# Dividing linked VectorE and GpSimd chains into single steps, with a new order of all steps, in a kernel of eight transformer stages

### What is the reference?

```python
def _layernorm(x, axis=-1, eps=1e-05):
    m = jnp.mean(x, axis=axis, keepdims=True)
    v = jnp.var(x, axis=axis, keepdims=True)
    return (x - m) / jnp.sqrt(v + eps)
...
def fake_quant_nvfp4(x, global_scale):
    sh = x.shape
    xb = x.reshape(sh[:-1] + (sh[-1] // BLOCK, BLOCK))
    amax = jnp.max(jnp.abs(xb), axis=-1, keepdims=True)
    sc = jnp.clip(amax / FP4_MAX * global_scale, 0.0, FP8_MAX)
    sc8 = sc.astype(jnp.float8_e4m3fn).astype(jnp.float32)
    dq = sc8 / global_scale
    safe_dq = jnp.where(dq == 0.0, 1.0, dq)
    a = jnp.clip(jnp.abs(xb) / safe_dq, 0.0, FP4_MAX)
    q = jnp.sign(xb) * _FP4_VALS[jnp.digitize(a, _FP4_MIDS)]
    return (q * dq).reshape(sh)
...
gate_out = nvfp4_linear(x, gate_w, s_in[0])
up_out = nvfp4_linear(x, up_w, s_in[0])
hidden = jax.nn.silu(gate_out) * up_out
return nvfp4_linear(hidden, down_w, s_in_down[0])
...
def _rms(x, w):
    return x * jax.lax.rsqrt(jnp.mean(x * x, axis=-1, keepdims=True) + EPS) * w
...
q = q * c + _rot_half(q) * sn
k = k * c + _rot_half(k) * sn
...
topv, topi = jax.lax.top_k(probs, K)
topv = topv / jnp.sum(topv, axis=-1, keepdims=True)
comb = jnp.sum(jax.nn.one_hot(topi, E, dtype=x.dtype) * topv[..., None], axis=-2)
for e in range(E):
    h = jax.nn.silu(x @ wg[e]) * (x @ wu[e])
    out = out + comb[..., e:e + 1] * (h @ wd[e])
```

### What was edited?

The linked chains of quantisation, of the weights' scales, of both norms, of the router's choice and the blend of its shares, of the attention sums, and of the rotary product and sum become parts of the list of their own. A step waits, as before, for the step ahead of it, now by its number in a common semaphore `piece` (GpSimd's rotary product: `rope_scaled`). The list grows by these steps; `PLACES` is new for all steps, and `FILL` has other counts at other steps. The quantised values of the two halves' inputs have columns of their own. The arithmetic is the same.

```diff
 
     def normed(slot, l, w, h):
         at(slot, "square", l, w, h)
+        at(slot + 0.001, "mean_square", l, w, h)
         at(slot + 0, "rsqrt", l, w, h)
         at(slot + 0.49, "scale", l, w, h)
         at(slot + 1.23, "features", l, w, h)
...
         at(slot + 0.55, "rope", l, g, h, j)
+        at(slot + 0.551, "rope_sum", l, g, h, j)
         at(slot + 1.22, "high", l, g, h, j)
...
+    def levels3(t, tensor, pieces):
+
+        for k in range(pieces):
+            us(t + 0.00001 * k, "levels3", tensor, k)
+
     def layer_norm(t, s, h):
         us(t, "ln_stats", s, h)
+        us(t + 0.001, "ln_mean", s, h)
         us(t + 0.11, "ln_rsqrt", s, h)
...
     def nvfp4_ffn(t, h):
         layer_norm(t, 3, h)
-        us(t + 1.65, "quantise_input3", h)
+        levels3(t + 1.65, h, INPUT_LEVELS)
+        us(t + 1.651, "quantise_input3", h)
         us(t + 7.7, "input3", h)
...
+         "levels3": "piece", "scaling3": "piece", "ln_stats": "piece", "square": "piece", "sums": "piece",
+         "top_values": "piece", "top_places": "piece", "top_numbers": "piece", "top_hot": "piece", "shares": "piece",
+         "shared": "piece", "blend": "piece",
...
 FILL = {
-    ("context_rows", 0, 0): 1, ("ln_features", 2, 1): 8, ("input3", 1): 15, ("maxima", 4, 0): 19, ("features", 0, 0, 0): 5,
-    ("features", 0, 1, 0): 5, ("features", 2, 1, 1): 11, ("features", 3, 0, 1): 7, ("project", 3, 0, 1, 0): 6,
-    ("project", 3, 1, 2, 1): 5, ("features", 3, 1, 2): 6, ("turn_x3",): 4, ("turn_probs3",): 5, ("turn_xn3",): 10,
+    ("context_rows", 0, 0): 4, ("turn2", 0, 0): 5, ("input3", 1): 11, ("maxima", 4, 0): 9, ("features", 0, 0, 0): 3,
+    ("features", 0, 1, 0): 12, ("features", 2, 1, 1): 13, ("features", 3, 0, 1): 7, ("project", 3, 0, 1, 0): 2,
+    ("project", 3, 0, 2, 1): 5, ("project", 3, 1, 1, 0): 1, ("features", 3, 1, 2): 4, ("route", 3, 2): 2, ("turn_probs3",): 4,
 }
...
-                    to_c, to_s, angle = rotary(rot_c, slot, l, h, j), rotary(rot_s, slot, l, h, j), angles(h, j, 1)
+                    to_s = rotary(rot_s, slot, l, h, j)
                     pool.wait_ge(rotated, number("rotate", *key))
-                    link(pool.tensor_tensor(to_s, to_s, angle, ALU.mult))
-                    pool.tensor_tensor(to_c, to_c, to_s, ALU.add).then_inc(rope_done, 1)
+                    pool.tensor_tensor(to_s, to_s, angles(h, j, 1), ALU.mult).then_inc(rope_scaled, 1)
+                elif part == "rope_sum":
+                    l, g, h, j = key
+                    slot = rope_slot(*key)
+                    to_c = rotary(rot_c, slot, l, h, j)
+                    pool.wait_ge(rope_scaled, number("rope", *key))
+                    pool.tensor_tensor(to_c, to_c, rotary(rot_s, slot, l, h, j), ALU.add).then_inc(rope_done, 1)
...
-                link(ins)
+                ins.then_inc(piece, 1)
+
+            def layer_mean(s, h):
+                dve.wait_ge(piece, number("ln_stats", s, h))
                 for t in half_tiles(h):
                     ins = nc.vector.bn_aggr(mean_var[:, t, :], stats[:, t, :])
                 ins.then_inc(ln_stats, 1)
...
-            def binades_of(src, g, cols):
+            def levels3(tensor, k):
+                if tensor < HALVES:
+                    src = half(xn, tensor).rearrange("p t (n b) -> p (t n) b", b=BLOCK)
+                    g, cols = 3, slice(tensor * HS, (tensor + 1) * HS)
+                else:
+                    t = tensor - HALVES
+                    src, g, cols = blocks_of(hid[:, t % TPH, :]), 4, hidden_cols3(t)
                 am, s8, magic, rq = (value_scales3(i, cols, by_block=True) for i in range(4))
                 values, round_by = nvt_values[:, 0, cols], nvt_values[:, 1, cols]
-                link(nc.vector.tensor_reduce(am, src, AX.X, ALU.max, apply_absolute_value=True))
-                link(nc.vector.tensor_scalar(am, am, 1.0 / 6.0, gscale[:, g:g + 1], ALU.mult, ALU.mult))
-                link(nc.vector.tensor_scalar(am, am, 448.0, None, ALU.min))
-                link(nc.vector.tensor_scalar(magic.bitcast(U32), am.bitcast(U32), 0x7F800000, None, ALU.bitwise_and))
-                link(nc.vector.tensor_scalar(magic, magic, 2.0 ** -6, 1.5 * 2.0 ** 20, ALU.max, ALU.mult))
-                link(nc.vector.tensor_tensor(s8, am, magic, ALU.add))
-                link(nc.vector.tensor_tensor(s8, s8, magic, ALU.subtract))
-                link(nc.vector.tensor_scalar(rq, s8, grec[:, g:g + 1], 1e-30, ALU.mult, ALU.max))
-                link(nc.vector.reciprocal(rq, rq))
-                link(nc.vector.tensor_scalar(rq, rq, 1.0 + 2.0 ** -22, None, ALU.mult))
-                link(nc.vector.tensor_tensor(blocks_of(values), src, value_scales3(3, cols), ALU.mult))
-                link(nc.vector.tensor_scalar(values, values, 6.0, -6.0, ALU.min, ALU.max))
-                link(nc.vector.tensor_scalar(round_by.bitcast(U32), values.bitcast(U32), 0x7F800000, None, ALU.bitwise_and))
+                if k > 0:
+                    dve.wait_ge(piece, number("levels3", tensor, k - 1))
+                elif tensor < HALVES:
+                    dve.wait_ge(xn_ready, number("ln_norm", 3, tensor))
+                    dve.wait_ge(rounded, number("round_weights3", 2))
+                else:
+                    dve.wait_ge(hid_done, number("hidden3", t))
+                    dve.wait_ge(rounded, number("round_hidden3", t - TPH) if t == TPH else number("round_weights3", 2))
+                    if t > TPH:
+                        dve.wait_ge(quantised, number("quantise_hidden3", t - TPH))
+                if k == 0:
+                    ins = nc.vector.tensor_reduce(am, src, AX.X, ALU.max, apply_absolute_value=True)
+                elif k == 1:
+                    ins = nc.vector.tensor_scalar(am, am, 1.0 / 6.0, gscale[:, g:g + 1], ALU.mult, ALU.mult)
+                elif k == 2:
+                    ins = nc.vector.tensor_scalar(am, am, 448.0, None, ALU.min)
+                elif k == 3:
+                    ins = nc.vector.tensor_scalar(magic.bitcast(U32), am.bitcast(U32), 0x7F800000, None, ALU.bitwise_and)
+                elif k == 4:
+                    ins = nc.vector.tensor_scalar(magic, magic, 2.0 ** -6, 1.5 * 2.0 ** 20, ALU.max, ALU.mult)
+                elif k == 5:
+                    ins = nc.vector.tensor_tensor(s8, am, magic, ALU.add)
+                elif k == 6:
+                    ins = nc.vector.tensor_tensor(s8, s8, magic, ALU.subtract)
+                elif k == 7:
+                    ins = nc.vector.tensor_scalar(rq, s8, grec[:, g:g + 1], 1e-30, ALU.mult, ALU.max)
+                elif k == 8:
+                    ins = nc.vector.reciprocal(rq, rq)
+                elif k == 9:
+                    ins = nc.vector.tensor_scalar(rq, rq, 1.0 + 2.0 ** -22, None, ALU.mult)
+                elif k == 10:
+                    ins = nc.vector.tensor_tensor(blocks_of(values), src, value_scales3(3, cols), ALU.mult)
+                elif k == 11:
+                    ins = nc.vector.tensor_scalar(values, values, 6.0, -6.0, ALU.min, ALU.max)
+                elif k == 12:
+                    ins = nc.vector.tensor_scalar(round_by.bitcast(U32), values.bitcast(U32), 0x7F800000, None, ALU.bitwise_and)
+                elif k == 13:
+                    ins = binade3(round_by)
+                elif k == 14:
+                    ins = nc.vector.tensor_tensor(blocks_of(values), blocks_of(values), blocks_of(round_by), ALU.add)
+                else:
+                    ins = nc.vector.tensor_tensor(blocks_of(values), blocks_of(values), blocks_of(round_by), ALU.subtract)
+                ins.then_inc(piece, 1)
+            def binade3(round_by):
                 return nc.vector.tensor_scalar(round_by, round_by, 1.0, 1.5 * 2.0 ** 22, ALU.max, ALU.mult)
-            def quantise(to, src, g, cols):
-                link(binades_of(src, g, cols))
-                values, round_by = (blocks_of(nvt_values[:, i, cols]) for i in range(2))
-                link(nc.vector.tensor_tensor(values, values, round_by, ALU.add))
-                link(nc.vector.tensor_tensor(values, values, round_by, ALU.subtract))
-                nc.vector.tensor_tensor(blocks_of(to), values, value_scales3(1, cols), ALU.mult).then_inc(quantised, 1)
...
             def quantise_input3(h):
-                dve.wait_ge(xn_ready, number("ln_norm", 3, h))
-
-                dve.wait_ge(rounded, number("round_weights3", 2))
-                quantise(xq_bf[:, h, :], half(xn, h).rearrange("p t (n b) -> p (t n) b", b=BLOCK), 3, input_cols3)
+                cols = slice(h * HS, (h + 1) * HS)
+                dve.wait_ge(piece, number("levels3", h, INPUT_LEVELS - 1))
+                nc.vector.tensor_tensor(blocks_of(xq_bf[:, h, :]), blocks_of(nvt_values[:, 0, cols]), value_scales3(1, cols),
+                                        ALU.mult).then_inc(quantised, 1)
...
-            def choose(l, h):
...
+            def choose(part, l, h):
+
```

(201 more changed lines are left out.)

237 lines of the change are left out of this document (104 added, 133 removed), and 178 rows, old and new, of the table PLACES.

### What did one profiled run look like?

How to read it: one execution, slowest core, us unless ns; L and a number is a source line. 1 busy time by engine, 2 the same in 40 slices (tenths; PEclk the granted TensorE clock), 3 DMA queues, 4 the chain that set the end, 5 groups by cost and what they waited for, 6 DMA issues and landing times. The chain is left out here.

```text
span 700.2 us, 16045 instructions; the slowest of 8 cores (698.1 to 700.2 us)
## 1 busy us (share of the span) xinstructions
PE 620.5 (89%) x5871; PEld 527.6 (75%) x5871; DVE 520.7 (74%) x1432; ACT 337.7 (48%) x741; POOL 276.7 (40%) x387
## 2 busy tenths in 40 slices
PE   3998798477888898999999999999999999799888
PEld 2887675246867787788899878889988879466678
DVE  5557696877998798878579998776999735783542
ACT  2233545132565646765436687653467434273321
POOL 6612481221585316656103576730247420451000
PEclk9999999799999999999999999999999999999998
DMA  7400000002061000000051010002301003700310
GB/s 198 135 1 1 0 2 1 0 0 99 1 168 45 27 1 15 15 2 32 2 153 42 15 29 1 3 31 80 104 28 29 1 32 113 249 1 2 119 63 5
DMA packets 13286, 32.31 MB, mean 46 GB/s; under 512 B 2917, under 2 KB 6143, under 8 KB 13082
## 3 DMA queue, kind: packets, MB, share of 16 engines
q1 hardware_dynamic: 13210, 31.28, 14.7%
HBM read 31.21 MB, written 0.07 MB: 45 GB/s over the span
## 5 line engine op out<-in xcount | busy, mean ns | idle before, releaser
L1975 ACT ACTIVATE probs_block<-psum 128x512 f32<-128x512 f32 x136 | 78.5, 599 | 62.6 <-PE psum L1606 52.2
L2498 DVE TENSOR_REDUCE negmax<-psum 128x2 f32<-128x1024 f32 (+3 forms) x104 | 87.1, 847 | 15.7 <-PE psum L1579 6.6
L1239 POOL TENSOR_TENSOR q_shift<-ident,negmax 64x256 fp32r<-64x256 f32 x104 | 66.8, 642 | 75.5 <-issue 42.7
L1226 POOL TENSOR_TENSOR rot_sin<-rot_sin,rope 128x256 f32<-128x256 f32 x80 | 63.1, 788 | 66.2 <-DVE rot_sin L2471 65.0
L1631 PEld LDWEIGHTS psum<-v_ones,probs_block 128*64 128x64 f32 x2176 | 67.4, 138 | 10.3 <-issue 6.5
L1631 PE MATMUL psum<-v_ones,probs_block 128*64 128x65 f32 x2176 | 73.6, 224 | 1.2 <-ACT probs_block L1975 0.7
L1227 POOL TENSOR_TENSOR rot_cos<-rot_cos,rot_sin 128x256 f32<-128x256 f32 (+1 forms) x88 | 65.1, 740 | 6.9
L2486 DVE TENSOR_TENSOR q_parts<-rot_cos,q_parts 64x256 fp32r<-64x256 f32 (+1 forms) x112 | 58.6, 523 | 9.1 <-ACT q_parts L1967 7.0
L1599 PE MATMUL psum<-q_parts,k_high 128*128 128x512 f32 x136 | 60.0, 441 | 2.5 <-ACT probs_block L1975 1.5
L1569 PE MATMUL psum<-k_high,q_parts 128*128 128x512 f32 (+3 forms) x208 | 54.2, 343 | 8.3 <-DVE negmax L2498 5.7
L1606 PE MATMUL psum<-q_shift,k_low 128*128 128x512 f32 x136 | 57.4, 422 | 3.2 <-POOL q_shift L1239 3.2
(11 more groups left out here) (385 smaller groups left out, 1570.9 us busy)
## 6 DMA issues: line engine op xcount, KB each, us to landing
stream<-in_expert_w SPq DMA_DIRECT2D x32, 384.0 KB, 3.6
stream<-in_expert_w SPq DMA_DIRECT2D x8, 768.0 KB, 6.6
aw<-in_attn_w SPq DMA_DIRECT2D x16, 224.0 KB, 2.6
wo_sb<-in_wo SPq DMA_DIRECT2D x4, 512.0 KB, 4.4
rope<-in_rope SPq DMA_DIRECT2D x1, 1024.0 KB, 6.3
nv_space<-in_nvw SPq DMA_DIRECT2D x1, 768.0 KB, 10.8
work<-in_l1wq SPq DMA_DIRECT2D x1, 512.0 KB
work<-in_l1wk SPq DMA_DIRECT2D x1, 512.0 KB
```

Of the source, the lines that this page charges most:

```text
L1226: link(pool.tensor_tensor(to_s, to_s, angle, ALU.mult))
L1239: ins = pool.tensor_tensor(q_shift[HD:P, g, :, cols], ident[mine, mine].unsqueeze(1).broadcast_to([HD, HPG, HD]), negmax[mine, i % 3, :].u ...
L1975: nc.scalar.activation(probs_block[:, b % PBUFS, :], bank[2 + b % SBUFS], ACT.Exp).then_inc(block_exp, 1)
L2498: nc.vector.tensor_reduce(negmax[:, i % 3, 2 * pair:2 * pair + 2], scores, AX.X, ALU.max, negate=True).then_inc(max_done, 1)
```

### What were the times without the change?

| | |
|---|---|
| time, median of 3 runs | 699.85 us |
| time of the profiled execution | 702.24 us |
| its span, slowest core | 700.2 us |
| granted TensorE clock of the cores | 0.969 to 0.980 |

### What happened to the run time?

Change in run time: +0.38%.

The changed kernel takes 703.69 us (median of 13 runs) against 699.85 us; the ratio is 1.0038, with a 95% interval of 1.0026 to 1.0051. The profiled execution took 704.18 us. Single executions that ran at 710 to 757 us count in the medians but are left out of every ratio and of what is said of the cores over several executions.

The account below looks back on a forecast made before the run. TensorE was taken to bound most of the run, with the gain to come from its waits: 0.5 + 1 + 3.5 + 1 = 6 us off 699.85 us gave about 694 us, range 683 to 704 us.

Parts of the forecast that it names:

- What the order itself was said to gain, 6 us: Whole run: small gaps 0.5, opening 1, waits for x and quantised values 3.5, row maxima 1, together 6 us off 699.85 us.
- Small gaps between the pieces, 0.5 us: VectorE's 0.03 us between steps and GpSimd's 6.9 us before 88 rotary sums: filling them gives at most 0.5 us.
- The opening, where the statistics of x go ahead of the masks, 1 us: Opening, where TensorE waited 10.7 us for x: statistics ahead of the masks, the longer taking 0.70 us, save about 1 us.
- The waits for x and for quantised values, 3.5 us: TensorE's remaining waits, 3.1 us for x and 7.6 us for quantised hidden values: a third comes back, 3.5 us.
- The waits for row maxima, 1 us less: Attention and expert stages, where TensorE waits 5.7 us for row maxima: a new order of all steps may take 1 us off.
- the way to a slower kernel that the prediction named, later row maxima: 150 to 600 us: delayed row maxima or rotary sums cost 8 us, about 706 us; slower by over 0.3% had 0.17.

### Why was the prediction wrong?

**The main cause.** The new order of steps moved TensorE's waits, and its spare matmuls no longer stood ahead of them: there are 82 where there were 107, and some stand behind a wait instead of in front. Near waits of 1.4 to 3.1 us the granted clock fell to 0.50 for some us of full work. With 69 spare matmuls added, most of them ahead of those waits, and nothing else changed the kernel took 695.33 us (ratio to the kernel before 0.993, 0.9909 to 0.9951, from three executions) instead of 703.69 us (1.0038): 1.1%, about 7.6 us, and the cores' mean clocks, 0.953 to 0.968 in the changed kernel, were 0.985 to 0.988. The Trainium skill, "TensorE: Matmul & The Clock Gate", section "HAM oscillation — how this bites in real kernels", describes waits that let the clock gate close, so that the next work starts at half rate. The trace agrees on the half rate and not on its start: after a wait of 1.5 us ahead of the first expert's product the slowest core does nine products 0.12 us apart, and only then do they start 0.21 us apart.

**The step that failed** was to take the idle time that the new order removes, a sum of 6 us, straight off the time, with TensorE's clock left as it was. The diff showed the table of spare matmuls with fewer of them at other steps, two of the three groups of the last attention gone, and the page before showed the clock lowest in the slice where, but for the opening, TensorE was least busy (4 tenths; the clock is 0.83 between 110 and 150 us). The sum had no term for that. Its size is the 1.1% above, less the 0.2% that more spare matmuls bring the old order too, so about 6 us (an estimate from the two). Of one place it was measured by itself: taking 15 of the last attention's spare matmuls out of the kernel before cost 0.42% (702.32 us), and putting them back in the changed kernel returned about 0.25% (701.36 us).

**What the order itself was said to gain, 6 us.** On cores with the same mean clock it does: with more spare matmuls in either order, a core at a clock of 0.988 spans 694.9 us in the old order and 688.4 us in the new (medians), one at 0.985 spans 695.8 and 689.8 us. Of the time, which goes by the slowest core, less arrives: 699.59 us (ratio 0.998) in the old order and 695.33 us (0.993) in the new, 0.5% or 3.5 us apart, as the spans of one execution lie 3.2 us apart in the old order and 5.1 us in the new. With the spare matmuls as they are in the change none of it arrived. That the sum comes near the 6 to 6.5 us is in part luck, as its terms missed both ways.

**Small gaps between the pieces, 0.5 us.** Right within what was measured: with the divided steps in the old order the kernel took 699.20 us, ratio 0.9985 (0.9974 to 0.9997), about 1 us. The division is harmless, and by itself nearly worthless.

**The opening, where the statistics of x go ahead of the masks, 1 us.** With more spare matmuls in either order, the new one is 1.3 us ahead at 62 us on the slowest cores and 1.7 us by the median of eight. Not only the masks made room: TensorE now begins on the context's values after 6.5 us instead of waiting 10.7 us for x.

**The waits for x and for quantised values, 3.5 us.** Undersized: between 123 and 170 us the lead of the new order grows from 0.8 to 6.2 us on the slowest cores (from 1.5 to 6.8 us by the median of eight); about 1 us of the 5.4 on the slowest cores is the clock's, which stood lower in the old order there (0.82 against 0.89).

**The waits for row maxima, 1 us less.** Wrong: they rose, from 5.7 to 8.3 us in the change, and to 9.4 us, against 5.4 us in the old order, when both orders had more spare matmuls. From 170 to 645 us the new order there lost 0.8 us of its lead. So the way to a slower kernel that the prediction named, later row maxima, exists, but at a tenth of the 8 us that it was given; the time did end slower for another reason, which wasn't among the rivals.

**The slowest core.** All eight cores do the same work, and I treated the time as one span. The falls differ from core to core: the spans reached from 694.0 to 702.2 us in one execution, and the time follows the worst. The median core of the changed kernel, 697.5 us over the executions, isn't far above that of the kernel before, 696.1 us over later ones. The Trainium skill, same page, section "What's actually happening", says that the unit which sets the clock runs free of the program, so one kernel meets it at different phases. The trace agrees: behind the same wait of 1.5 us ahead of the first expert's product the clock fell 0.4 us after its end on core 2 and 1.1 us after it on core 6, and on core 5 it stayed at 1.00.

**What stays open.** The new order's own table of spare matmuls was replaced at several places at once; apart from the last attention's share, how the 1.1% divides among the waits around 70, 165, 570, 600 and 650 us wasn't measured. Nor was the same number of spare matmuls run at places without waits, so that number and place aren't told apart by one run. What speaks for the place: the new order with the kernel before's table, 25 more but made for the old waits, took 700.27 us (1.0003), a third of the way, and 33 more in the old order were worth 0.2%.

### What carries over to other kernels?

When a kernel keeps TensorE's clock up with spare matmuls, these belong to the waits and not to the steps: after every change of order, look at the granted clock of each core in short windows and put the spare work ahead of each wait that is left, so that it ends as the wait does. Judge an order only at an equal clock, and look at all cores, since a clock that falls at different places spreads the spans and the slowest one counts. A wait in front of full work can cost as much behind it as in it: after the one of 1.5 us the slowest core ran at half rate for about 3.5 us (an estimate from its windows), which is 1.7 us of work.

### What did the runs show of the hardware?

- In the profiled execution of the kernel before, all eight cores ran at a steady 0.81 near the end, cores 0 to 3 from about 677 us on and cores 4 to 7 from about 657 us on, with TensorE full for much of it. On core 2 every window of 2 us between 680 and 686 us shows 0.81, so it is no mixture of long stretches at 1.00 and 0.50; the last of the three:

```profile
684.00:686.00 2.00, 2.00 (x17) 2.00 (x16) 0.00 (x0) 0.58 (x1) 0.00 (x0) 0.81 0.00 0
```

  None of the seven other profiled executions shows it, also not the two with the most spare matmuls, so these don't bring it about; what does is open. Such an execution is a poor reference for the last 40 us, and its mean clocks of 0.969 to 0.980 are lower than the 0.973 to 0.988 of the same kernel's executions beside the experiments.
- Idle time isn't needed in one piece: in the new order the wait of 1.8 us at 168 us (for row maxima) lies between groups of short matmuls and shorter waits, and the clock fell around it on seven of eight cores. On core 6 it was at 0.50 from 165 us on, before that wait, when TensorE had not idled for more than 0.55 us in one piece since 150 us; between 162 and 163 us it was busy for 0.42 us. With 7 spare matmuls in the wait and 3 more behind, the clock fell there on one core of eight.
